# Cross-attention and mixture of experts in one kernel: the front's instruction order is changed on five engines

**Trace summary.** The page is one execution under the profiler, slowest core; times in us unless marked ns, Lnnn a source line. Parts: engine busy times, 40 slices in busy tenths (PEclk is TensorE's granted clock), DMA queues, the critical chain, the costliest instruction groups (busy, mean ns, idle before and its releaser), DMA issues.

```text
span 205.8 us, 2980 instructions
## 1 busy us (share of the span) xinstructions
PE 125.2 (61%) x676; PEld 102.6 (50%) x676; DVE 93.9 (46%) x385; ACT 67.9 (33%) x170; POOL 88.8 (43%) x105
## 2 busy tenths in 40 slices
PE   2869073814917298299889478999885436960000
PEld 1758062812705186187677456887673335850000
DVE  4538729494451343345654264455660312337004
ACT  3263351516310161235363235555441114320000
POOL 8392478764778447200007700000067771005750
PEclk9999855555795879759999999999999555797555
DMA  4999931141111123113233322233231311123311
GB/s 107 325 393 389 426 150 51 35 119 55 51 51 38 38 68 99 40 38 102 54 91 92 102 64 80 77 89 97 73 101 53 102 51 55 37 78 143 76 51 51
DMA packets 21464, 21.57 MB, mean 105 GB/s; under 512 B 2299, under 2 KB 18376, under 8 KB 21192
## 3 DMA queue, kind: packets, MB, share of 16 engines
q1 hardware_dynamic: 19400, 17.18, 25.6%
q0 software_dynamic: 2048, 4.20, 7.2%
HBM read 11.28 MB, written 10.09 MB: 104 GB/s over the span
## 4 chain that ended last, share of the span: by engine, by line
PE 39%; another core or an unknown queue 16%; issue 13%; DVE 12%; DMA 7%; ACT 4%; POOL 4%; SPq 2%; POOLq 1%; DVEq 0%; ACTq 0%
PE bank L982 10%; PE bank L961 6%; PE bank L964 6%; PE bank L962 5%; PE bank L973 5%; DMA w_raw<-w_cols 3%; PE bank L949 3%; PE bank L927 3%; POOL w_raw L411 2%; DMA xt<-x_sorted 2%; DVE x L631 2%; ACT xn L488 1%; DMA w_raw<-y_sorted,slots 1%; DVE st L654 1%
## 5 line engine op out<-in xcount | busy, mean ns | idle before, releaser
L411 POOL DMA_INDIRECT w_raw<-y_sorted,slots x32 | 34.0, 1062 | 81.2 <-DMA y_sorted<-ob 72.4
L401 POOL DMA_INDIRECT x_sorted<-xn,slots x32 | 32.2, 1006 | 16.7 <-issue 12.6
L510 ACT ACTIVATE sg<-bank 128x256 f32<-128x256 f32 x53 | 20.0, 382 | 55.5 <-PE bank L964 36.7
L961 PE MATMUL bank<-w,xhT 128*128 x53 | 26.5, 499 | 15.5 <-ACT xhT L503 11.5
L787 DVE TENSOR_TENSOR y<-bank,sg 128x256 f32<-128x256 f32 x53 | 21.9, 423 | 30.5 <-ACT sg L510 23.4
L982 PE MATMUL bank<-w,yT 128*128 x212 | 32.2, 300 | 5.0 <-issue 3.7
L982 PEld LDWEIGHTS bank<-w,yT 128*128 128x128 f32 x212 | 29.2, 212 | 6.1 <-issue 6.0
L795 DVE COPY ob<-bank 128x256 f32<-128x256 f32 (+1 forms) x28 | 11.5, 410 | 27.6 <-PE bank L982 14.5
L962 PE MATMUL bank<-w,xhT 128*128 x53 | 23.2, 437 | 0.0
L964 PE MATMUL bank<-w,xlT 128*128 x53 | 23.1, 435 | 0.0
L973 PE MATMUL bank<-ident,y 128*128 128x128 f32 x106 | 18.2, 297 | 5.7 <-ACT yT L517 4.0
(11 more groups left out here) (115 smaller groups left out, 153.8 us busy)
## 6 DMA issues: line engine op xcount, KB each, us to landing
xt<-x_sorted SPq DMA_DIRECT2D x25, 128.0 KB, 2.3
y_sorted<-ob SPq DMA_DIRECT2D x25, 128.0 KB, 1.8
w_raw<-w_cols SPq DMA_DIRECT2D x4, 512.0 KB, 7.6
x_sorted<-zeros SPq DMA_DIRECT2D x2, 960.0 KB, 14.3
x_sorted<-zeros SPq DMA_DIRECT2D x1, 1472.0 KB, 17.0
x<-x_rows SPq DMA_DIRECT2D x4, 256.0 KB, 6.8
xT<-x_cols SPq DMA_DIRECT2D x4, 256.0 KB, 6.9
w<-w_cols SPq DMA_DIRECT2D x1, 1024.0 KB, 14.2
```

What stands on the lines that cost most here:

```text
L401: nc.gpsimd.indirect_dma_start(out=x_sorted[g], out_offset=bass.IndirectOffsetOnAxis(ap=slots[:, b, i:i + 1], axis=0), in_=xn2[:, b * J + ...
L411: nc.gpsimd.indirect_dma_start(out=ga[:, b, i, :], out_offset=None, in_=y_sorted[g], in_offset=bass.IndirectOffsetOnAxis(ap=slots[:, b, i: ...
L510: nc.scalar.activation(sg[:, k % NSG, :], h_ps[k % 2][:, 0:F], ACT.Silu).then_inc(s_sg, 1)
L961: nc.tensor.matmul(o, high, w_high, start=True, stop=False)
```

**Starting point.**

- time, median of 3 runs: 206.52 us (205.91 to 206.61)
- the profiled execution's own time: 207.58 us
- its span: 205.8 us
- TensorE matmul busy: 125.2 us (61%)
- VectorE busy: 93.9 us (46%)
- GpSimd busy: 88.8 us (43%)
- ScalarE busy: 67.9 us (33%)
- chain that ended last: PE 39%, "another core or an unknown queue" 16%, issue 13%, DVE 12%

**Reference program.**

```python
# B=4 batches, T=512 rows, D=128; 77 context keys; E=8 experts, top 2, inner width 256; float32
xn   = layernorm(x)
q, k, v = xn@Wq.T + bq, ctx@Wk.T + bk, ctx@Wv.T + bv
x    = x + softmax(q @ k.T) @ v                 # attention
xn2  = layernorm(x)
probs = softmax(xn2 @ router_w.T)
topk_w, sel = top_k(probs, 2)
h    = einsum('td,eid->tei', xn2, w1)            # 2*256 columns an expert
y    = h[..., 256:] * silu(h[..., :256])
x    = x + einsum('tei,ehi,te->th', y, w2, combine(sel, topk_w))
```

**Modification.** Only the order of work changes, and three things that the order needs: the PSUM bank of each batch's scores, the waits of TensorE that guard these banks, and two helpers that are cut in two (`move_keys` into `move_m` and `move_cb`, `scores` into `scores` and `score_max`). Work, sizes and the number of instructions that compute stay.

```diff
...
 
         def sc_of(b):
-            return bank[4 + b % 2]
+            return bank[(5, 4, 0, 5)[b]]
 
         def av_of(b, j):
...
             sp.dma_start(lpack[:, 0:LP], later_pack).then_inc(s_lpack, 16)
             sp.dma_start(vb[:, 0:D], bv_row.to_broadcast([KEYS, D])).then_inc(s_bv, 16)
-            load_w1(0)
             load_rows(1)
             load_cols(1)
-            load_w1(1)
+            load_w1(0)
             load_rows(2)
             load_cols(2)
+            load_w1(1)
             load_w1(2)
-            load_w1(3)
             fill(0)
             load_rows(3)
             load_cols(3)
+            load_w1(3)
             sp.dma_start(w2[:], w2_cols).then_inc(s_w2, 16)
             for g in range(1, G):
...
 
             first_norm(0)
+            first_norm(1)
+            first_norm(2)
             split_w1(0)
             split_w1(1)
-            first_norm(1)
+            second_norm(0)
             split_w1(2)
-            split_w1(3)
-            first_norm(2)
-            second_norm(0)
-            first_norm(3)
-            split_w1(4)
             scatter(0, 0)
             second_norm(1)
+            first_norm(3)
             scatter(0, 1)
+            split_w1(3)
+            split_w1(4)
+            second_norm(2)
             split_w1(5)
-            second_norm(2)
             scatter(1, 0)
             scatter(1, 1)
...
                 nc.scalar.activation(kT[:, a:z], k_ps[:, a:z], ACT.Identity, bias=bk).then_inc(s_k, 1)
 
-            def move_keys(i):
+            def move_m(i):
                 a, z = KEY_PARTS[i]
                 b0, b1 = a // KEYS, z // KEYS
...
                 nc.scalar.activation(m[:, b0:b1, 0:KEYS], m_ps[:, a:z].rearrange("p (b k) -> p b k", k=KEYS),
                                      ACT.Copy).then_inc(s_m, 1)
+
+            def move_cb(i):
+                a, z = KEY_PARTS[i]
                 act.wait_ge(s_cb_ps, i + 1)
                 nc.scalar.activation(cbias[:, a:z], cb_ps[:, a:z], ACT.Copy).then_inc(s_cb, 1)
...
 
             move_k(0)
-            move_keys(0)
-            round_w1(0)
-            round_w1(1)
+            move_m(0)
+            move_cb(0)
             move_k(1)
             move_xw(0)
             softmax_exp(0)
-            round_w1(2)
-            round_w1(3)
+            move_m(1)
             move_eT(0)
-            move_keys(1)
-            round_w1(4)
-            round_w1(5)
-            normalise(0)
+            move_cb(1)
+            round_w1(0)
+            round_w1(1)
             move_xw(1)
             softmax_exp(1)
+            round_w1(2)
             move_eT(1)
-            round_w1(6)
-            round_w1(7)
+            round_w1(3)
+            round_w1(4)
+            normalise(0)
+            round_w1(5)
             move_xw(2)
             softmax_exp(2)
+            round_w1(6)
             move_eT(2)
+            round_w1(7)
             normalise(1)
             move_xw(3)
             softmax_exp(3)
+            move_eT(3)
             normalise(2)
-            move_eT(3)
 
             for q in range(-1, PAIRS + 1):
...
                         in1=cbias[:, b * KEYS:(b + 1) * KEYS], op0=ALU.mult, op1=ALU.add)
                 last.then_inc(s_score, 1)
+
+            def score_max(b):
                 dve.wait_ge(s_score, b + 1)
                 r = slice(b * J, (b + 1) * J)
...
             first_stats(0)
             rep_bv()
+            first_stats(1)
             scores(0)
+            score_max(0)
             move_u()
-            first_stats(1)
+            first_stats(2)
             move_v(0)
+            scores(1)
+            score_max(1)
             attend(0)
             second_stats(0)
             select(0)
-            first_stats(2)
+            move_v(1)
             keep_ranks(0)
+            norm_bias(0)
             pack(0)
-            norm_bias(0)
-            scores(1)
-            move_v(1)
-            first_stats(3)
+            scores(2)
+            score_max(2)
             attend(1)
             second_stats(1)
             select(1)
-            scores(2)
+            first_stats(3)
             keep_ranks(1)
             tile_table(0)
-            for e in range(W1_POOL, E):
-                split_w1(e)
             norm_bias(1)
             attend(2)
...
             select(2)
             scores(3)
+            score_max(3)
             keep_ranks(2)
             pack(1)
             norm_bias(2)
+            for e in range(W1_POOL, E):
+                split_w1(e)
 
             split_x(0)
...
                 if i >= 1:
                     pe.wait_ge(s_m, i)
-                    pe.wait_ge(s_cb, i)
                 nc.tensor.matmul(m_ps[:, a:z], wq_c[:], kT[:, a:z], start=True, stop=True).then_inc(s_m_ps, 1)
                 pe.wait_ge(s_bqrep, 1)
+                if i >= 1:
+                    pe.wait_ge(s_cb, i)
                 nc.tensor.matmul(cb_ps[:, a:z], bq_rep[:], kT[:, a:z], start=True, stop=True).then_inc(s_cb_ps, 1)
 
...
                 pe.wait_ge(s_m, 1 if b == 0 else 2)
                 pe.wait_ge(s_wr, 1)
-                if b >= 2:
-                    pe.wait_ge(s_seen, b - 1)
-                    pe.wait_ge(s_x2, J * (b - 1))
+                if b == 2:
+                    pe.wait_ge(s_k, 2)
+                if b == 3:
+                    pe.wait_ge(s_seen, 1)
+                    pe.wait_ge(s_x2, J)
                 for j in range(J):
                     last = nc.tensor.matmul(sc_of(b)[:, j * SC:(j + 1) * SC], xT[:, b, j * P:(j + 1) * P], m[:, b, :],
...
             project_keys(1)
             route_values()
+            fold_query(1)
             project_values(0)
             pe.wait_ge(s_ident, 1)
             transpose_attn(0)
+            score(1)
             weigh_values(0)
-            fold_query(1)
-            score(1)
+            score(2)
             project_values(1)
-            count(0)
             transpose_attn(1)
             weigh_values(1)
-            score(2)
-            count(1)
+            count(0)
             transpose_attn(2)
             score(3)
+            count(1)
             weigh_values(2)
             count(2)
...
 
             load_experts(0)
+            pe.wait_ge(s_seen, 3)
+            pe.wait_ge(s_x2, 3 * J)
             pe.wait_ge(s_w1lo_p, W1_POOL)
             pe.wait_ge(s_w1lo_v, E - W1_POOL)
...
```

**After the run.** Faster: a run takes 3.1% less time than it did.

The kernel after takes 200.86 us (median of 10 runs, 198.06 to 204.35); the kernel before takes 206.07 us beside it (10 runs, 203.86 to 206.94). The ratio is 0.969 with a 95% interval of 0.963 to 0.975. It compares fast executions alone, and the profiled execution of the kernel before (207.58 us) was a slow one, so a difference of a microsecond or two from its trace proves nothing by itself. The ratio stands for 6.4 us less (5.2 to 7.6 us by its interval); the prediction was 3.5 us. The profiled execution of the kernel after took 200.75 us, its span is 199.0 us.

The account below looks back on a forecast made before the run. The prediction took the kernel to be bound by the expert stage running on TensorE from its first `expand`, held before by TensorE's own list. That start comes 3.5 us earlier: 206.5 - 3.5 = 203.0 us, range 200.0 to 206.8 us.

Parts of the forecast that it names:

- the rest shifts with it: Expert stage: everything after the first `expand` moves as much as that start, 3.5 us earlier, giving 203.0 us.
- the waits without a releaser: Where scatters and expert stage overlap: waits of 6.79 and 5.14 us, which a shift can change by some us; not sized.
- the start 3.5 us earlier: Start of the expert stage: the first `expand` moves from 50.90 us to near 47.3 us.
- terms of the front: Work before the first `expand`: the steps on TensorE, VectorE and GpSimd whose times give its start near 47.3 us.
- The first scatter: GpSimd, batch 0: slots near 28 us, so the first scatter moves only from 29.76 us to about 28 us.
- The transposes of batch 3: TensorE, batch 3's exponentials: these transposes should end near 43 us instead of 47.2 us.
- GpSimd was to end last: End of the front: GpSimd's scatters, splits and norms last to 46 us; the first `expand` follows near 47.3 us.
- GpSimd was not what held the start before: Front before the change: GpSimd's last split ended at 43.1 us; TensorE's batch 3 transposes, from 46.02 us, held the start.
- The way to slower: Front: slots of batch 0 at 32 us put the start at 51.5 us or later, about 207.8 us; slower chance 0.12.

Follow-up runs that it names:

- the attention order alone: The changed kernel with loads, GpSimd's list, ScalarE's weight roundings and VectorE's two splits put back; early scores, banks and waits kept: 206.99 us, ratio 1.005.
- all but the attention order: The changed kernel with each batch's scores again behind the sums of the batch before, banks and waits of before; the rest kept: 207.82 us, ratio 1.003.

**Why the prediction had the way right and the size wrong.**

The main cause of the measured outcome: the change lets GpSimd begin its scatters of batches 1 and 2 at 43.73 us instead of 48.29 us, and the kernel's end goes with that start. With everything of the change kept and GpSimd's list held from these scatters on by 5.4 us (to 49.11 us), the kernel took 208.43 us, ratio 1.005 to the kernel before, although its first `expand` started at 45.39 us. Part of that loss was a wait of VectorE for a norm of batch 3 that stands in the same list, so the run shows that this part of GpSimd's list must be early, and not that the scatters alone cost it. With only the first `expand` held back by 2.7 us, the last copy of results came at 177.79 us, for 177.92 us in the changed kernel; the time, of four executions, had a ratio of 0.978 (0.967 to 0.988), against 0.969 for the change.

- The step that failed: the prediction let the kernel's end follow the first `expand` ("the rest shifts with it"). It named the waits without a releaser as what it couldn't size and left them in the sum as they were. The runs showed in its place that the end goes with GpSimd's scatters of batch 1: with the first `expand` 5.5 us earlier than before and these scatters 0.8 us later than before the kernel was no faster (1.005), and over eight traces the time from these scatters to the last copy of results is 133.9 to 136.4 us, that from the first `expand` 128.8 to 139.3 us. While GpSimd issues scatters the stage gets less done: in the changed kernel TensorE was busy 4.61 of 14 us there and 18.48 of 20 us behind them.
- The size: the forecast had the start 3.5 us earlier, the first `expand` moved 4.65 us, the scatters of batch 1 4.56 us, and the time fell by 6.4 us (5.2 to 7.6 us). So 1.1 us of the miss are terms of the front that were mis-sized, as the next points tell. What the other 1.8 us are stays open. In the one pair of traces the last scatter ends 5.56 us earlier (78.44 for 84.00 us), partly because GpSimd waited 2.77 us instead of 4.14 us for batch 3's rows, and the last copy of results 6.75 us earlier; but the trace of the kernel before with idle matmuls added has its last copy at 182.81 us, 1.9 us ahead of that of the kernel before, so differences of this size are not safe to split.
- The first scatter was to move only to about 28 us, since the counts of batch 0 wait for the sums of batch 1. The order was right, the term mis-sized: the slots were ready at 24.3 us and the first scatter started at 25.42 us. Every TensorE group had been priced by the durations of before. Batch 2's scores, the values, the transposes and batch 1's sums took 1.02, 0.63, 0.60 and 1.17 us; the same kinds of group took 1.91, 1.10, 1.15 and 2.16 us before. That is 2.9 us.
- The transposes of batch 3 were to end near 43 us. They ended at 38.6 us: the direction right, the same term mis-sized.
- GpSimd was to end last, with the first `expand` near 47.3 us. It started at 46.25 us. GpSimd's last split ended at 43.55 us; last came VectorE's two splits, over at 44.77 us, and TensorE's first transposes of sorted rows followed at 45.03 us. VectorE was late because of GpSimd, which the sum didn't have: three of its small instructions took 5.03 us beside GpSimd's splits (1.01, 2.79 and 1.23 us), for 0.49 us where no split ran.
- GpSimd was not what held the start before, the prediction said. So far as the first `expand` goes, that holds: TensorE's transposes of batch 3 ended at 47.2 us, GpSimd's split at 43.1 us. For the end of the kernel it was the wrong question. In the kernel before, GpSimd stood idle for 3.76 us before the scatters of batch 1, whose slots VectorE finished at 48.26 us. In the kernel after the slots are done at 42.37 us and GpSimd's own list, done with its last split at 43.55 us, is what comes last.
- The gain needs both halves. With the attention order alone the kernel took 206.99 us (ratio 1.005): the slots could come early, but GpSimd reached its first scatter only at 32.28 us, behind a wait of 7.91 us for batch 3's statistics. With all but the attention order it took 207.82 us (1.003): the scatters of batch 1 started at 50.98 us. With GpSimd's list alone put back it took 211.41 us (1.024): 54.03 us.
- The way to slower was a late first scatter, with slots at 32 us, the start at 51.5 us and a time of 207.8 us (by the prediction's own shift it would be 207.1 us). It did not happen with the whole change, but it exists: with GpSimd's list put back the slots of batch 0 were ready at 29.8 us, GpSimd's first scatter came at 38.54 us behind its own waits, and the ratio was 1.024.

**What to carry to other kernels.**

Where an engine issues many small indirect DMAs under another stage, find the start and end of that burst and the busy share of the other engines in it, pause and aftermath apart: if they stand still in the burst, its start may be the critical event, and not the first instruction of the stage. When a front is reordered, put into each engine's list only waits that the next critical item needs anyway; a norm or a split of a later batch ahead of the first scatter made GpSimd wait 4.9 to 7.9 us. Test a proposed critical point by holding it alone for some us, and its rival alone, and see which the end follows. A hold in an engine's list holds everything behind it too: look in the trace for who waits for that, as here for a norm among the scatters.

**What the runs showed of the hardware.**

While GpSimd scatters, ScalarE and VectorE wait far beyond their data: 5.3 us for counts done at 58.63 us, 5.8 us for transposes done at 59.58 us, both without a releaser that the profile names, and both end within a microsecond or two of the burst's end at 65.8 us. In the kernel before the same copy by ScalarE came at 71.08 us, 1.1 us behind the end of its burst. The first 6 us of the overlap are free of it: TensorE was busy 5.75 of 6 us from 46 us on, while the scatters were already running. And it is not the scatters' own: while GpSimd issues 16 gathers from 143.35 to 164.07 us, TensorE is busy 12.62 of 23 us, for 27.72 of 31 us from 112 to 143 us, where GpSimd issues nothing. The chain of waits of the kernel after has there:

```profile
147.22 6.15 another core or an unknown queue
...
160.25 5.96 another core or an unknown queue
```

That the stage stands still for some us at a time in long bursts of indirect DMAs is shown; by what path was not tried and stays open.

VectorE stood still behind GpSimd's weight splits in another, plainer way. The timeline of the kernel after, twice:

```profile
21.46 1.26 POOL L391 TENSOR_TENSOR w<-w_raw,w 128x512 fp32r<-128x512 f32 x1
...
21.73 1.01 DVE L669 SCALAR_TENSOR_TENSOR nbias<-mv,rstd 128x4 f32<-128x4 f32 x1
...
38.26 2.79 DVE L705 TENSOR_TENSOR slot_e<-seen,base 128x32 f32<-128x32 f32 x1
38.50 2.49 POOL L391 TENSOR_TENSOR w<-w_raw,w 128x512 fp32r<-128x512 f32 x2
```

And the same instruction in the kernel with the attention order alone, where no split ran then:

```profile
21.70 0.15 DVE L669 SCALAR_TENSOR_TENSOR nbias<-mv,rstd 128x4 f32<-128x4 f32 x1
```

An instruction of 4 columns takes 0.15 us alone and 1.01 us under a split; one of 32 columns, which takes 0.19 us at 41.67 us, ends 0.06 us after two splits, at 41.05 us for 40.99 us, though its row starts 0.24 us ahead of the first. Beside the same splits, instructions with one operand in PSUM kept their time (L618 took 0.91 us at 16.24 us, under a split of 16.11 us). The Trainium skill's page "SBUF — State Buffer", section "Who interferes with whom", says that a VectorE instruction with two SBUF inputs contends with a GpSimd instruction that reads SBUF; these rows agree. It also says there that TensorE and ScalarE never wait on anyone. That is said of SBUF ports; ScalarE's 8.22 us before its copy of the transposes, 5.8 us of them with the transposes done, then have another cause, which no run here shows.

TensorE ran at two speeds: eight score matmuls took 1.84 us at 14.36 us and 1.02 us at 17.34 us in one kernel, about the ratio of its two levels, 1.2 and 2.4 GHz. The granted clock reads 1.00 in both stretches, so before its first fall this column can't tell them apart; it reads 0.50 from 24 us on, after TensorE had stood idle since 21.6 us. The page "TensorE: Matmul & The Clock Gate" of the Trainium skill, section "What's actually happening", says that the throttled state is the default and activity releases it. The trace agrees as far as the first groups are slow; but with TensorE busy without a gap from 10.5 us the scores at 18.30 us still took 1.91 us, while the kernel with the attention order alone had them at 1.02 us from 14.97 us on.
